# One wait moved from a load to a copy in the K stage, and router waits set on narrower events

## The edit

In the K stage the load of a chunk's first block no longer waits for `kdma[c-1]`. The first copy of each block into `xtc` waits for it instead. In the router, the score matmuls of row tile rt wait for the copy of the scores of tile rt-1 out of PSUM instead of for the end of that tile, and this copy waits for the exponential of tile rt-1, which reads the same SBUF columns. The matmuls that expand the gates of a group of 512 rows wait for the router tiles of this group instead of for all 16.

```diff
-        def ln_tr(i, dest_fn, dest_r0):
+        def ln_tr(i, dest_fn, dest_r0, war_tok=None):
...
                 t_ev = A("dve", lambda E, dc=dc, r0=dest_r0, df=dest_fn: E.tensor_copy(
                     df(dc, r0, r0 + 128), pbv(dc % 2, 0, 128)),
-                    waits=[t_tr], inc=("dve", 1), chain=True)
+                    waits=[t_tr, war_tok if dc == 0 else None],
+                    inc=("dve", 1), chain=True)
...
         g_done = {}
+        cp_done = {}
+        exp_done = {}
         for rt in range(ORT):
...
             if rt > 0:
-                waits.append(g_done[rt - 1])
+                waits.append(cp_done[rt - 1])
             t_sc = A("pe", mk_sc(), waits=waits, inc=("pe", 1))

             t_cp = A("dve", lambda E: E.tensor_copy(scw[:, 0:S], scp[0][:, 0:S]),
-                     waits=[t_sc], inc=("dve", 1), chain=True)
+                     waits=[t_sc, exp_done.get(rt - 1)], inc=("dve", 1),
+                     chain=True)
+            cp_done[rt] = t_cp
...
             t_exp = A("act", lambda E: E.activation(
                 out=scw[:, 3 * S:4 * S], in_=scw[:, 0:S], func=AF.Exp,
                 bias=w1(24)), waits=[t_ein], inc=("act", 1), chain=True)
+            exp_done[rt] = t_exp
...
+            NRTG = GR // 128
             for jc in range(JC):
-                gxw = [g_done[ORT - 1], tok_consts, tok_awb]
+                gxw = [g_done[gi * NRTG + NRTG - 1], tok_consts, tok_awb]
...
                 nbk = LnBatch(
                     [xb[(c + 1) * CH + sb * 128:(c + 1) * CH + (sb + 1) * 128, :]
-                     for sb in range(NSUB)],
-                    extra_waits=[kdma.get(c - 1)])
+                     for sb in range(NSUB)])
...
                     ev = ln_tr(kst_ids[c + 1][sb],
                                lambda dc, a, bb, c=c: xtc((c + 1) % 2, dc, a, bb),
-                               sb * 128)
+                               sb * 128, war_tok=kdma.get(c - 1))
```

## The program it belongs to

```python
xn = layernorm(x)                          # x: (2, 8192, 2048) f32
q, k, v = xn @ Wq + bq, xn @ Wk + bk, xn @ Wv + bv      # 16 heads of 128
attn = softmax(q @ k^T / sqrt(128) + causal_mask) @ v
sc = xn @ Wr^T                             # 32 experts, top 2 kept
g = softmax(sc) * top2_mask;  g = g / (g.sum() + 1e-8)
ffn = einsum(g, xn @ U, V)                 # rank 16 for each expert
out = x + attn @ Wo + bo + ffn * (0.9 + 0.2 * (g @ sigmoid(attr @ Wa)))
```

## The kernel as it stood

| what | before |
|---|---|
| median of 4 runs (lowest to highest) | 6227.28 us (6101.71 to 6398.13) |
| the profiled execution's own time | 6132.47 us |
| its span, slowest core (all cores) | 6130.9 us (6064.0 to 6130.9) |
| TensorE busy | 4411.7 us, 72% |
| VectorE busy | 1749.2 us, 29% |
| ScalarE busy | 2040.1 us, 33% |
| K matmuls, L640, busy | 1007.8 us |
| chain that ended last: PE, ACT, DVE, DMA | 47%, 18%, 14%, 7% |
| in it: store `xnt_scr<-pa`, load `xs<-xb` | 4%, 2% |

### One profiled run, no edit

One profiled execution on the slowest core, in us unless ns is written; L12 is line 12 of the kernel. 1 busy time (PEld: TensorE's weight loads), 2 busy tenths in 40 slices (PEclk: granted clock), 3 DMA queues, 4 the chain that ended last, 5 costly groups with the idle time before them and its releaser, 6 DMA issues.

```text
span 6130.9 us, 76679 instructions; the slowest of 8 cores (6064.0 to 6130.9 us)
## 1 busy us (share of the span) xinstructions
PE 4411.7 (72%) x25636; PEld 2076.3 (34%) x25636; DVE 1749.2 (29%) x4886; ACT 2040.1 (33%) x2066; POOL 62.0 (1%) x112
## 2 busy tenths in 40 slices
PE   2882257776767677759999967777777777667599
PEld 0330123332323233324444433333333333333244
DVE  3215443223232222102212112222222222222544
ACT  1551002112121211100000026666666666666211
POOL 0000000000000000000000000000000000000000
PEclk9895577887878778879999989998999999999699
DMA  6211502132231313162222231112111111210333
GB/s 98 51 46 28 83 1 55 42 77 48 60 64 42 83 42 78 45 138 66 73 83 83 69 90 32 32 32 58 37 32 32 32 32 44 50 32 1 66 101 116
DMA packets 292446, 348.05 MB, mean 57 GB/s; under 512 B 141249, under 2 KB 241634, under 8 KB 289250
## 3 DMA queue, kind: packets, MB, share of 16 engines
q1 hardware_dynamic: 265122, 252.82, 14.4%
q0 software_dynamic: 26944, 90.32, 8.9%
HBM read 305.49 MB, written 125.83 MB: 70 GB/s over the span
## 4 chain that ended last, share of the span: by engine, by line
PE 47%; ACT 18%; DVE 14%; issue 9%; DMA 7%; another core or an unknown queue 3%; DVEq 1%; SPq 0%; ACTq 0%; POOL 0%; POOLq 0%
ACT ptp L834 17%; PE pf L715 14%; PE pf L640 13%; DVE ptp L844 4%; PE pf L865 4%; DMA xnt_scr<-pa 4%; PE pf L970 4%; PE pf L409 3%; PE scp L819 3%; PE scp L365 3%; DVE pa L369 2%; DVE pv L286 2%; DMA xs<-xb 2%; DVEq L1016 1%
## 5 line engine op out<-in xcount | busy, mean ns | idle before, releaser
L834 ACT ACTIVATE ptp<-scp,cst 128x1024 bf16<-128x1024 f32 x1280 | 1426.9, 1115 | 1709.3 <-PE scp L819 1217.0
L865 PE MATMUL pf<-pw,ptp 128*128 128x129 bf16 x10240 | 919.3, 228 | 609.4 <-DVE ptp L844 316.5
L865 PEld LDWEIGHTS pf<-pw,ptp 128*128 128x128 bf16 x10240 | 646.7, 100 | 1290.6 <-issue 1282.2
L640 PE MATMUL pf<-pa,pw 128*128 128x512 bf16 x4096 | 1007.8, 412 | 10.6 <-DVE pa L369 10.6
L715 PE MATMUL pf<-pw,pa 128*128 128x512 bf16 x4096 | 885.8, 379 | 87.2 <-DMA pa<-xnt_scr 87.2
L365 PE MATMUL scp<-ids,xs 128*128 128x128 bf16 x1536 | 360.6, 243 | 785.1 <-DVE pa L369 383.5
L844 DVE TENSOR_TENSOR ptp<-ptp,pm 128x512 bf16<-128x512 bf16 x1024 | 435.1, 425 | 1501.2 <-ACT ptp L834 1444.5
L819 PE MATMUL scp<-xs,pw 128*128 128x512 bf16 x2560 | 818.0, 408 | 41.1 <-DMA xs<-qu_scr 41.1
L369 DVE COPY pa<-scp 128x128 bf16<-128x128 bf16 x1536 | 345.3, 225 | 1034.7 <-PE scp L365 946.5
L640 PEld LDWEIGHTS pf<-pa,pw 128*128 128x128 bf16 x4096 | 423.1, 104 | 570.8 <-issue 165.9
L715 PEld LDWEIGHTS pf<-pw,pa 128*128 128x128 bf16 x4096 | 401.1, 98 | 572.0 <-issue 89.9
(11 more groups left out here) (81 smaller groups left out, 1122.0 us busy)
## 6 DMA issues: line engine op xcount, KB each, us to landing
xs<-xb POOLq DMA_DIRECT2D x64, 512.0 KB, 9.5
kt_scr<-pa SPq DMA_DIRECT2D x16, 2048.0 KB, 12.3
xnt_scr<-pa SPq DMA_DIRECT2D x16, 2048.0 KB, 18.0
pa<-xnt_scr SPq DMA_DIRECT2D x16, 2048.0 KB, 10.1
v_scr<-pa SPq DMA_DIRECT2D x16, 2048.0 KB, 14.3
pw<-kt_scr SPq DMA_DIRECT2D x16, 2048.0 KB, 8.5
pw<-v_scr SPq DMA_DIRECT2D x128, 256.0 KB, 5.4
pm<-xo SPq DMA_DIRECT2D x64, 256.0 KB, 2.9
```

What stands on the lines that cost most here:

```text
L640: ins = E.matmul(pf[kc % 4][:, 0:CH], wchunk(dc, kc * 128, (kc + 1) * 128), xtc(c % 2, dc, 0, CH), start=(dc == 0), stop=(dc == DC - 1))
L834: tex = A("act", lambda E, k=k: E.activation(out=ptp_(k - 1, 0, 2 * QT), in_=scb_(k - 1, 0, 2 * QT), func=AF.Exp, bias=cst[:], scale=SCALE ...
L865: ins = E.matmul(pso_(j), ptp_(km, j * 128, (j + 1) * 128), vh(b, km), start=(km == 0 and j % 2 == 0), stop=(km == nk - 1 and (j % 2 == 1 ...
```

## Forecast, written ahead of the run

TensorE was taken to bound the K stage, though not at its full rate. Removing 18 us of waits in 14 chunks, about 250 us, plus some 5 us in the router, took 6132 us to about 5880 us, range 5790 to 5980.

## On the chip

New time over old: 0.970, so faster.

The changed kernel takes 0.970 of the time before, with a 95% interval of 0.9628 to 0.9772; the profiled execution took 5921.23 us, where that of before took 6132.47 us. The median of all its runs (6215.34 us of 7, beside 6148.68 us of 10 of before) can't be used for this, since it includes executions in which one die ran at a lower granted clock; the ratio compares the undisturbed ones.

A forecast was written before the change was run, and what follows sets the result against it.

The forecast's parts named there:

- The main cause: K stage: the load waits for a store whose buffer it never touches; freeing it removes about 20 us a chunk, less 2.
- The first term: K stage, before a chunk's transposes: TensorE's wait for normalization, averaging 15.3 us a chunk, goes in 14 chunks.
- The second: K stage, first copy: the 4.6 us wait before the third transpose goes, less 2 us for the copy's wait on the store.
- the sum: K stage: 14 chunks x 18 us = about 250 us gained, nearly all of it on the path.
- the overlapped copy: Router: only the short copy behind a tile's gate transpose is overlapped with the next tile's scores, some 5 us in all.
- The narrower wait of the gate expansion: Router's gate expansion: the narrower wait changes nothing, since TensorE reaches it after all tiles anyway.
- The prediction's rival: K stage: loads and stores collide, store lands over 20 us later, time stays about 6150 us; within 2% given 0.08.

## Looking back

### Why the prediction was right in its mechanism, and which term was mis-sized

**The main cause, as predicted.** A chunk's input loads had to wait for the store of a buffer that they don't touch. The loads landed late, layernorm ended late, and TensorE stood idle ahead of the first transposes of each of 14 chunks. On core 2 this wait fell from 213.3 to 11.8 us and the K stage from 1632.9 to 1420.8 us, while the K matmuls were busy for as long (1006.9 and 1010.2 us). With the router's waits as before and only the K part of the change, the K stage took 1379.6 us on cores 2, 3, 6 and 7, whose clock was that of the changed kernel (1626.4 before, 1404.7 with the whole change, same cores). With only the router part it took 1613.5 us (1610.5 before, both the mean of all cores), and the kernel 0.9962 of before (0.9908 to 1.0017).

**It was the late event, not the wait.** With the wait put back on the load and the store issued a chunk earlier, the K stage took 1366.3 and 1366.7 us on cores 2 and 3 (1632.9 and 1646.4 before), whose granted clock there was 0.87 and 0.88.

**What was mis-sized: the rest at the first copy, on the slowest cores.** The prediction took off 15.3 us of waiting for normalization and 4.6 us of waiting for the first copy, put 2 us back for the copy's new wait on the store, and came to 14 x 18 = 250 us. The first term held: on core 2 the wait fell by 201.5 us, 14.4 a chunk. The second did not. The wait for copies fell by 186.5 - 176.3 = 10.2 us, 0.7 a chunk instead of 2.6. On this core the first copy comes 25.3 us after the chunk's boundary, where its transpose is ready at 21.4.

Two things hold it there, and they end within about a microsecond of each other. The store lands at 24.1 us, later than before (17.2 us), and the last block's load, whose layernorm work VectorE must do ahead of the copy, lands at 20.2 us, with 5 us of VectorE work behind it. VectorE waited 54.1 us for this load in the 14 chunks and only 4.1 us more for the store. The prediction named the store alone, with 0 to 4 us for the load beside it; that the load itself would hold VectorE it left out.

With the store issued a chunk earlier, so that the copy no longer waited for it, this load landed at 15 us and the copy came at 21.8 and 21.9 us on cores 2 and 3. With the layernorm work moved behind the copies as well, the copy came at 22.3 us on core 2 and the wait fell to 128.8 us. So the rest had been worth 47.5 us there; the earlier store alone gives it, and that the layernorm work has to move too is not shown.

The term is not off everywhere. On cores 4 to 7 the copy already came at 22.2 to 23.0 us, and the wait for copies fell by 2.8 to 3.9 us a chunk. With the K part alone it fell on core 2 by 186.5 - 131.6 = 54.9 us, 3.9 a chunk, the load landing at 15.8 us, and the K stage of cores 2, 3, 6 and 7 fell by 246.8 us, close to the 250 of the sum. Why the load landed later on core 2 of the changed kernel stays open.

**What the sum left out.** The gap between K and V grew by 8.5 us (89.6 to 98.1, mean of the cores; 93.5 to 105.3 on core 2). Neither part of the change alone makes it grow: with the K part alone it was 88.9 us on cores 2, 3, 6 and 7 (89.9 before, 102.5 with the whole change), with the router part alone 88.6 us in the mean of all cores. Issuing the store of the normalized rows a chunk earlier, with the layernorm work moved as well, brought it to 81.8 us, so the last stores' landing is part of it; why it grew in this execution is open. On core 2 the K stage's 212.1 us and the score stage's 8.7 us, less these 11.8, make 209.0 us; its span fell by 196.4, and the other 12.6 lie in small differences of the other stages, whose cause was not looked for.

**The router.** The prediction allowed 5 us for the overlapped copy; the score stage gave 8.7 us, 0.58 for each of 15 tile steps. The narrower wait of the gate expansion was said to change nothing, since TensorE reaches it after all router tiles; its own effect was not run alone.

**The way to the other side.** The prediction's rival had the store landing 20 us later and eating the gain. Loads and stores did collide, but the store's median landing on core 2 went from 18.1 to 23.6 us, not to 38. The total of 0.970 (0.963 to 0.977) is 184 us (140 to 228) of the 6132 us of the profiled execution, less than the 250 us forecast, which lies outside this interval, while the forecast range of 5790 to 5980 us holds the 5948 us that the ratio makes of it. Between the two profiled executions it was 211 us.

### What to carry to other kernels

Put a wait for a buffer on the first instruction that writes this buffer, not on the head of the chain that leads there: in an in-order queue everything behind it waits too. Before crediting the gain in full, list all that stands ahead of the released work in its engine's order: here the layernorm work on a load that had become the neighbour of the store ended as late as the store itself, on the slowest cores, and issuing the store a chunk earlier, which let both end sooner, gave the rest. The Trainium skill, in "Perfetto Trace Analysis", section "Optimization Strategy", says that the same gap repeating can mean too few buffers; in this trace a gap of 11 to 15 us a chunk (by core), 14 times, went without any buffer added, so look for what the gap's releaser waited for first.

### What was not expected of the hardware

A load on GpSimd's queue and a store on SyncE's delayed each other. On core 2 the 2 MB store of normalized rows took 23.6 us from issue to landing with the last block's load beside it, and 18.1 us before, when no load left until it had landed. This load took 14.5 us, where the other three of a chunk, with no store beside them, took 5.6 to 6.1 (medians). The Trainium skill, in "DMA: Bandwidth & Descriptors", section "Issuing engines are not separate DMA queues", states that such transfers run on the same 16 DMA engines and interleave; the trace agrees, in that each took longer beside the other.

How long a store takes also differs by core and by execution: in the changed kernel the first store of a chunk landed after 7.9 us on core 4 and after 14.7 us on core 2, in the mean of 14 chunks, with the same program on both, and with the K part alone after 7.8 us on core 2. What the cores share there was not tried.

TensorE's mean granted clock on core 2, from 1000 to 2200 us, rose from 0.81 to 0.86 with the shorter idle stretches, but the K matmuls gained nothing by it: 1006.9 us busy before, 1010.2 us after. While they ran it was 0.90 before and 0.89 after. The mean is over time, and what went was time in which no matmul ran: in TensorE's idle stretches before, the clock was 0.67 in the mean.
